# Sparse attention's threshold search: two tiles in one sum, marks from GpSimd, a bound from the mean, a tile that changes engines

**Trace summary.** One profiled execution on the slowest core, in us unless ns is written; L12 is line 12 of the kernel. 1 busy time (PEld: TensorE's weight loads), 2 busy tenths in 40 slices (PEclk: granted clock), 3 DMA queues, 4 the chain that ended last, 5 costly groups with the idle time before them and its releaser, 6 DMA issues. The chain is left out here.

```text
span 13496.0 us, 166156 instructions
## 1 busy us (share of the span) xinstructions
PE 9294.6 (69%) x55802; PEld 5827.8 (43%) x55802; DVE 9115.5 (68%) x15996; ACT 6906.4 (51%) x12024; POOL 3762.2 (28%) x7640
## 2 busy tenths in 40 slices
PE   4555543444544543669998899555699999997777
PEld 4555532333332333334444444454455555554333
DVE  5666637999999998456666666466566666665566
ACT  0010016988888988115555555211366666665444
POOL 6777702322322322420000000111122222222333
PEclk8887855555555555559999999655799999998888
DMA  2333200000000000332222222111000000000433
GB/s 89 97 97 95 87 5 4 3 4 3 3 4 3 3 3 3 86 67 39 36 39 36 37 38 35 31 35 31 12 5 4 6 6 6 6 6 14 82 73 74
DMA packets 490276, 439.76 MB, mean 33 GB/s; under 512 B 335985, under 2 KB 398103, under 8 KB 487143
## 3 DMA queue, kind: packets, MB, share of 16 engines
q1 hardware_dynamic: 440263, 296.62, 10.6%
q0 software_dynamic: 49312, 134.45, 3.3%
HBM read 347.07 MB, written 83.80 MB: 32 GB/s over the span
## 5 line engine op out<-in xcount | busy, mean ns | idle before, releaser
L1190 ACT ACTIVATE cs_junk_a<-cs_s,cs_cand 128x1056 bf16<-128x1056 f32 (+1 forms) x2080 | 2408.9, 1158 | 353.7 <-PEq L54 213.4
L2730 PE MATMUL es_ps_s<-es_qt,es_kz 128*128 128x352 f32 (+1 forms) x6912 | 2218.0, 476 | 95.0 <-issue 50.8
L2644 DVE TENSOR_SCALAR_CACHE_REDUCE es_sc<-es_ps_s 128x1056 f32<-128x1056 f32 (+1 forms) x1152 | 1445.3, 1256 | 995.7 <-PE es_ps_s L2730 995.1
L1137 DVE TENSOR_SCALAR_CACHE_REDUCE cs_junk_d<-cs_s,cs_cand 128x1056 bf16<-128x1056 f32 x1664 | 2082.8, 1306 | 42.6 <-issue 25.0
L1896 ACT ACTIVATE ds_pt<-ds_ps 128x512 f32<-128x512 f32 (+2 forms) x2624 | 1418.7, 567 | 1090.9 <-PE ds_ps L1815 710.1
L1685 DVE TENSOR_REDUCE ds_mx<-ds_ps 128x2 f32<-128x1024 f32 (+3 forms) x1536 | 1422.3, 954 | 664.6 <-PE ds_ps L1654 489.0
L2620 ACT ACTIVATE es_ex<-es_sc,es_nmax 128x1056 bf16<-128x1056 f32 (+1 forms) x1152 | 1352.9, 1174 | 973.7 <-DVE es_sc L2644 969.0
L2730 PEld LDWEIGHTS es_ps_s<-es_qt,es_kz 128*128 128x128 f32 (+1 forms) x6912 | 1284.1, 188 | 878.7 <-issue 179.4
L362 POOL DMA_INDIRECT as_g<-in_fmap,as_idx x1024 | 1205.3, 1177 | 436.2 <-issue 308.4
L1811 PE MATMUL ds_ps<-ds_q,ds_ky 99*128 99x512 bf16 (+4 forms) x5376 | 1024.4, 269 | 159.5 <-issue 108.5
L1037 PE MATMUL cs_ps_s<-cs_eye,cs_s 128*128 128x128 f32 (+1 forms) x1296 | 290.0, 404 | 929.6 <-ACT cs_s L1028 929.6
(11 more groups left out here) (503 smaller groups left out, 16804.3 us busy)
## 6 DMA issues: line engine op xcount, KB each, us to landing
fs_gb_all<-gates_t SPq DMA_DIRECT2D x96, 704.0 KB, 10.3
ds_q<-qk SPq DMA_DIRECT2D x384, 132.0 KB, 3.8
attended<-ds_ot SPq DMA_DIRECT2D x256, 70.1 KB
hs_ot<-attended SPq DMA_DIRECT2D x64, 280.5 KB
as_gq<-in_a_qfeat SPq DMA_DIRECT2D x16, 1024.0 KB
as_g<-in_fmap,as_idx POOLq DMA_INDIRECT x1024
ds_ky<-qk SPq DMA_DIRECT2D x384, 33.0 KB, 3.8
qk<-gs_hi SPq DMA_DIRECT2D x64, 165.0 KB, 2.1
```

What stands on the lines that cost most here:

```text
L1137: dve.tensor_scalar(junk_d[:, t], s[:, of, t], cand[:, of, t:t + 1], None, ALU.is_ge, ALU.add, accum_out=cnt[:, of, t:t + 1]).then_inc(s_c ...
L1190: act.activation(junk_a[0:n, t - ACT_TILES[0][0]], s[0:n, of, t], ACT.Sign, bias=cand[0:n, of, t:t + 1], scale=-1.0, accum_out=cnt[0:n, of ...
L2644: dve.tensor_scalar(sc[0:n, u % NB], ps_s[0:n, u % 2, :, 0:PART], -0.125, None, ALU.mult, ALU.min, accum_out=nmax[0:n, t, h:h + 1]).then_i ...
L2730: last = pe.matmul(ps_s[0:n, u % 2, j, 0:PART], kz[:, p % 2, hh, t // 3, 128 * (t % 3):128 * (t % 3) + n], qt[:, p % 2, j, :], start=True, ...
```

**Starting point.**

| what | value |
|---|---|
| median of 3 runs | 13493.92 us (13491.96 to 13518.09) |
| the profiled execution | 13497.81 us, its span 13496.0 us |
| VectorE busy over the span | 9115.5 us (68%) |
| ScalarE busy | 6906.4 us (51%) |
| GpSimd busy | 3762.2 us (28%) |
| VectorE count of a tile, 128x1056 | 1664 times, 1306 ns |
| VectorE's small update operations, 128x4 | three a round, 165 ns each, starting about 0.2 us apart |
| ScalarE count of a tile | 2080 times, 1158 ns |
| GpSimd's small updates, 128x2 and 128x3 | ten a round, 195 to 292 ns each |

**Computes.**

```python
qkv = x @ W_qkv + b_qkv                      # q, k, v
scores = einsum('bqd,bkd->bqk', q, k) / sqrt(64)
thr = top_k(scores, 528)[0][..., -1:]        # half of 1056
sparse_mask = (scores >= thr)
attn = softmax(scores * sparse_mask, axis=-1)
out = einsum('bqk,bkd->bqd', attn, v) @ W_out + b_out
```

**Change tried.** Lower bound: the pass over each score tile for its minimum is gone. Twice the mean of a row less its maximum is taken instead, with a small slack; the mean comes from the keys' sum (ScalarE's accumulator on a copy it makes anyway) and nine one-column matmuls, and VectorE does some more small operations once a sequence.

Counting: VectorE writes marks of 2048 for tile 0 (bf16), then adds the marks of tile 2 to them in one operation with a sum, so that one sum holds two counts; for the other pair GpSimd makes the marks of tile 1, and VectorE adds tile 3. Tile 4 is counted by VectorE in rounds 0 to 11 and by ScalarE in rounds 12 to 25. VectorE's update now has six small operations. GpSimd makes the marks of round r before it updates ScalarE's candidates of round r.

```diff
-DVE_TILES = (0, 1, 2, 3)
-ACT_TILES = ((4, 5), (6, 7, 8))
+COUPLES = ((2, 0), (3, 1))
+LONE = 4
+HANDED_AT = 12
+def act_tiles(r):
+    return ((5, 6), (7, 8)) if r < HANDED_AT else ((LONE, 5, 6), (7, 8))
...
-            dve.wait_ge(s_sk, t + 1)
-            chain(dve.tensor_reduce(low[0:n, to, t:t + 1], s[0:n, to, t], axis=AX, op=ALU.min))
...
+            for p, (a, b) in enumerate(COUPLES):
+                if p == 0:
+                    dve.tensor_scalar(marks[:, p], s[:, of, b], cand[:, of, b:b + 1], FIELD, ALU.is_ge, ALU.mult).then_inc(s_mk, 1)
+                    dve.wait_ge(s_mk, r + 1)
+                else:
+                    if r < HANDED_AT:
+                        count_lone(dve, of)
+                    dve.wait_ge(s_pm, r + 1)
+                dve.scalar_tensor_tensor(junk_p[:, p], s[:, of, a], cand[:, of, a:a + 1], marks[:, p], ALU.is_ge, ALU.add,
+                                         accum_out=both[:, p:p + 1]).then_inc(s_cp, 1)
+
+        def mark(pool, of, r):
+            b = COUPLES[1][1]
+            if r:
+                pool.wait_ge(s_dc, r)
+            pool.tensor_scalar(marks[:, 1], s[:, of, b], cand[:, of, b:b + 1], FIELD, ALU.is_ge, ALU.mult).then_inc(s_pm, 1)
...
+            dve.wait_ge(s_cp, 2 * (r + 1))
+            chain(dve.tensor_scalar(whole[:], both[:], -float(KEEP), ROUNDER, ALU.add, ALU.add))
+            chain(dve.scalar_tensor_tensor(less[:, 0:2], whole[:], ROUNDER, both[:], ALU.subtract, ALU.subtract))
+            chain(dve.scalar_tensor_tensor(hit[:, of, 0:2], both[:], FIELD * KEEP, rng[:, of, 0:2], ALU.is_ge, ALU.mult))
...
                     for r in range(ROUNDS):
-                        for g, tiles in enumerate(ACT_TILES):
+                        mark(pool, of, r)
+                        for g, tiles in enumerate(act_tiles(r)):
```

More of the change, by code:

```diff
@@ L821 @@
 KEEP = SEQ // 2
+SUMS = 448
 ROUNDS = 26
 PIECE = 352
-DVE_TILES = (0, 1, 2, 3)
-ACT_TILES = ((4, 5), (6, 7, 8))
+COUPLES = ((2, 0), (3, 1))
+LONE = 4
+HANDED_AT = 12
+FIELD = 2048.0
+ROUNDER = 1.5 * 2.0 ** 34
+SLACK = 2.0 ** -13
+def act_tiles(r):
+    return ((5, 6), (7, 8)) if r < HANDED_AT else ((LONE, 5, 6), (7, 8))
 def height(t):
@@ L856, in l0_attention @@
         kt = k.sb("kt", [128, SEQ])
+        ksum = k.sb("ksum", [128, 1])
         v = k.sb("v", [128, 2, NT, C])
@@ L867, in l0_attention @@
         z = k.sb("z", [128, 2, NT])
-        junk_d = k.sb("junk_d", [128, 4, SEQ], BF16)
+        both = k.sb("both", [128, 2])
+        whole = k.sb("whole", [128, 2])
+        less = k.sb("less", [128, 3])
+        mean = k.sb("mean", [128, NT])
+        size = k.sb("size", [128, 2, NT])
+        marks = k.sb("marks", [128, 2, SEQ], BF16)
+        junk_p = k.sb("junk_p", [128, 2, SEQ])
+        junk_d = k.sb("junk_d", [128, SEQ], BF16)
         junk_a = k.sb("junk_a", [128, 5, SEQ], BF16)
@@ L891, in l0_attention @@
         s_sk = k.sem("scores_kept")
-        s_low = k.sem("lowest_scores")
-        s_rng = k.sem("intervals")
-        s_cd = k.sem("dve_counts")
+        s_tot = k.sem("score_sums")
+        s_mk = k.sem("tiles_marked")
+        s_cp = k.sem("pair_counts")
+        s_cl = k.sem("lone_counts")
+        s_dc = k.sem("dve_candidates")
+        s_pm = k.sem("tiles_marked_by_pool")
         s_ca = [k.sem("act_counts_0"), k.sem("act_counts_1")]
@@ L923, in _ @@
                 chain(pool.memset(low[:], 0.0))
+                chain(pool.memset(mean[:], 0.0))
                 chain(pool.memset(cnt[:], 0.0))
@@ L960, in keep_keys @@
             act.wait_ge(s_k, 1)
-            act.activation(kt[:], ps_s[:, 0, :, 0:PIECE], ACT.Copy).then_inc(s_kt, 1)
+            act.activation(kt[:], ps_s[:, 0, :, 0:PIECE], ACT.Copy, accum_out=ksum[:]).then_inc(s_kt, 1)
         def keep_values(act, to):
@@ L973, in keep_scores @@
                               accum_out=top[0:n, to, t:t + 1]).then_inc(s_sk, 1)
-            dve.wait_ge(s_sk, t + 1)
-            chain(dve.tensor_reduce(low[0:n, to, t:t + 1], s[0:n, to, t], axis=AX, op=ALU.min))
         def intervals(dve, chain, to):
+            dve.wait_ge(s_sk, NT)
+            dve.wait_ge(s_tot, 1)
+            twice = 2.0 * 0.125 / SEQ
             chain(dve.tensor_scalar(nshift[:, to], top[:, to], 0.0, -1.0, ALU.max, ALU.mult))
+            chain(dve.tensor_scalar(mean[:, 0:8], ps_m[:, 0, SUMS:SUMS + 8], twice, None, ALU.mult))
+            chain(dve.tensor_scalar(mean[0:TAIL, 8:9], ps_m[0:TAIL, 0, SUMS + 8:SUMS + 9], twice, None, ALU.mult))
+            chain(dve.scalar_tensor_tensor(size[:, 0], top[:, to], -1.0, top[:, to], ALU.mult, ALU.max))
+            chain(dve.scalar_tensor_tensor(size[:, 1], mean[:], -1.0, mean[:], ALU.mult, ALU.max))
+            chain(dve.tensor_tensor(low[:, to], mean[:], top[:, to], ALU.subtract))
+            for i in range(2):
+                chain(dve.scalar_tensor_tensor(low[:, to], size[:, i], -SLACK, low[:, to], ALU.mult, ALU.add))
             chain(dve.tensor_tensor(rng[:, to], top[:, to], low[:, to], ALU.subtract))
@@ L984, in queries, with sums @@
             act.activation(qt[:], ps_s[:, 1, :, 0:PIECE], ACT.Copy).then_inc(s_qt, 1)
+        def sums(pe):
+            pe.wait_ge(s_vk, 1)
+            for t in range(NT):
+                n = height(t)
+                last = pe.matmul(ps_m[0:n, 0, SUMS + t:SUMS + t + 1], qt[:, 128 * t:128 * t + n], ksum[:], start=True, stop=True)
+            last.then_inc(s_tot, 1)
         def head_products(pe, after_tail):
@@ L1010, in head_products @@
                 n = height(t)
+                if t == 2:
+                    sums(pe)
                 if t >= 2:
@@ L1111, in l0_attention, with count_pairs, count_lone, halve @@
         HEAD_AT = NT + 3
+        def count_pairs(dve, of, r):
+            for p, (a, b) in enumerate(COUPLES):
[13 more added lines that the diff above has]
+            pool.tensor_scalar(marks[:, 1], s[:, of, b], cand[:, of, b:b + 1], FIELD, ALU.is_ge, ALU.mult).then_inc(s_pm, 1)
+        def count_lone(dve, of):
+            dve.tensor_scalar(junk_d[:], s[:, of, LONE], cand[:, of, LONE:LONE + 1], None, ALU.is_ge, ALU.subtract,
+                              accum_out=less[:, 2:3]).then_inc(s_cl, 1)
+        def halve(dve, chain, of, r):
+            lone = r < HANDED_AT
+            d = slice(0, 5 if lone else 4)
+            a = slice(2, 5 if lone else 4)
+            dve.wait_ge(s_cp, 2 * (r + 1))
+            chain(dve.tensor_scalar(whole[:], both[:], -float(KEEP), ROUNDER, ALU.add, ALU.add))
+            chain(dve.scalar_tensor_tensor(less[:, 0:2], whole[:], ROUNDER, both[:], ALU.subtract, ALU.subtract))
+            chain(dve.scalar_tensor_tensor(hit[:, of, 0:2], both[:], FIELD * KEEP, rng[:, of, 0:2], ALU.is_ge, ALU.mult))
+            if lone:
+                dve.wait_ge(s_cl, r + 1)
+            chain(dve.scalar_tensor_tensor(hit[:, of, a], less[:, 0:a.stop - 2], -float(KEEP), rng[:, of, a], ALU.is_le, ALU.mult))
+            chain(dve.scalar_tensor_tensor(low[:, of, d], hit[:, of, d], 0.5 ** (r + 1), low[:, of, d], ALU.mult, ALU.add))
+            if r + 1 < ROUNDS:
+                dve.scalar_tensor_tensor(cand[:, of, d], rng[:, of, d], 0.5 ** (r + 2), low[:, of, d], ALU.mult, ALU.add).then_inc(s_dc, 1)
+                dve.wait_ge(s_dc, r + 1)
         def search(b, of, before, more):
@@ L1133, in _ @@
                     chain = Chain(dve, s_chain)
-                    d = slice(0, len(DVE_TILES))
                     for r in range(ROUNDS):
[L1136 to L1143, removed]
+                        count_pairs(dve, of, r)
+                        halve(dve, chain, of, r)
                         if before:
@@ L1163, in _ @@
                     for r in range(ROUNDS):
-                        for g, tiles in enumerate(ACT_TILES):
+                        mark(pool, of, r)
+                        for g, tiles in enumerate(act_tiles(r)):
                             a = slice(tiles[0], tiles[-1] + 1)
                             n = 4 * r
-                            pool.wait_ge(s_ca[g], len(tiles) * (r + 1))
+                            pool.wait_ge(s_ca[g], 2 * (r + 1) + (max(0, r + 1 - HANDED_AT) if g == 0 else 0))
                             pool.tensor_scalar(hit[:, of, a], cnt[:, of, a], 0.0, 0.5 ** (r + 1), ALU.is_le, ALU.mult).then_inc(s_up[g], 1)
@@ L1184, in _ @@
                     for r in range(ROUNDS):
-                        for g, tiles in enumerate(ACT_TILES):
+                        for g, tiles in enumerate(act_tiles(r)):
                             if r:
                                 act.wait_ge(s_up[g], 4 * r)
+                            if (r, g) == (HANDED_AT, 0):
+                                act.wait_ge(s_dc, HANDED_AT)
                             for t in tiles:
                                 n = height(t)
-                                act.activation(junk_a[0:n, t - ACT_TILES[0][0]], s[0:n, of, t], ACT.Sign, bias=cand[0:n, of, t:t + 1], scale=-1.0,
```

(1 more changed line is left out.)

**Predicted.** VectorE's time was taken as the kernel's. Gains of 410 us, less 95 for coupling and 125 for the port, gave 190 us less: 13,300 us, range 13,060 to 13,600.

**Outcome.** Run time went up by 4.7%.

The changed kernel takes 14,134.49 us (median of 4 runs, 14,133.86 to 14,136.31) against 13,496.92 us: a ratio of 1.047, 95% interval 1.045 to 1.049. It is 638 us slower, 1.53 us in each of the 416 rounds of search (16 sequences of 26 rounds).

The account below looks back on a forecast made before the run.

Parts of the forecast that it names:

- VectorE's counting loses 260 us: Search rounds on VectorE: summed pairs, the lone tile in twelve rounds and six updates save 16 x 16 = 260 us.
- The bound from the mean gives 150 us: Each block on VectorE: dropping nine 1.25 us minimum passes, less 1.8 us of new small operations, saves 150 us.
- GpSimd's marks take about 1.1 us: GpSimd's marks in each search round: about 1.1 us, priced by a cast of that width.
- Coupling costs 95 us and the port 125: Search rounds: VectorE's second pair waits for GpSimd's marks, 95 us; port stalls of 0.3 us a round, 125 us.
- The exclusion on the port serialises, 13,640 us: Search rounds, rival: GpSimd's updates and marks lack room, VectorE stands 1.1 us or more, 460 us; chance of slower 0.30.

**Why the prediction was wrong.**

Forecast were 13,300 us, 190 us less; measured were 14,134, 638 us more and outside the range. The main cause is that GpSimd became the engine that sets every round, and its marks are half of what fills it: 3.87 us undisturbed, 4.21 on average. GpSimd was busy for 30% of the search before and for 89% after. With the same marks made by VectorE instead, 0.76 us each, the kernel took 13,364 us, 771 us less than the change and 138 less than the kernel before beside it.

- "VectorE's counting loses 260 us": about right, by two estimates. VectorE's new waits are 1,036 us and the bound gives 188 back; the kernel lost 638, which leaves about 1,036 - 188 - 638 = 210 us for the counting itself. With all marks on VectorE the kernel was 50 us slower than with the bound alone, although the added marks took 317 us (416 of 0.762), which leaves about 267. Marks of 0.75 us undisturbed (forecast 0.7), against 1.31 for a count, and pairs at 1.31 us were priced well.
- "The bound from the mean gives 150 us": measured alone, 188 us. Both gains together, forecast as 410 us, come to 398 or 455 by these estimates.
- "GpSimd's marks take about 1.1 us": this is the step that failed. It was taken from a cast of 1056 columns, one input and no arithmetic, 1.06 us. The comparison and multiplication over the same columns takes 3.87, without the multiplication 2.96. A cast is no price for a tensor-scalar on this engine. The Trainium skill, GPSIMD Engine Reference, section 4.1, calls one-input elementwise work of this engine roughly line-rate; the cast agrees with that and the tensor-scalar, at 3.7 ns a column, does not, and the measurement decides.
- "Coupling costs 95 us and the port 125": coupling is VectorE's wait for marks that stand behind ScalarE's updates, and the port is the forecast's name for what makes GpSimd wait while VectorE runs a two-input operation. Both terms hung on the price of the marks. VectorE waited 1,036 us for marks, 2.49 us a round, where the two terms together are 0.53. GpSimd's round has to hold the marks (4.21 us) and ten small updates (4.04 us), 8.25 us with the gaps still to add, where VectorE needs 4.4 to 5.7 us by the forecast's reckoning without the tail and head work, and was busy for 7.3 us of each early round with it. With the marks cut to half of the columns, 2.29 us, VectorE still waited 429 us and the kernel took 13,505 us, no better than before. Marks of twice the length in the forecast already make nearly twice the 220 us of both terms.
- "The exclusion on the port serialises, 13,640 us", the forecast's way to a slower kernel, in which GpSimd and VectorE's two-input operations run one after the other: the mechanism was there. GpSimd's small updates grew from 2.31 to 4.04 us a round, and with two of VectorE's tiles counted one by one, by one-input operations in place of its marks and one of its two summed pairs, the kernel was 340 us faster although VectorE had more to do. But this rival took over the price of 1.1 us too, and so fell 490 us short. These waits cost little once GpSimd is off the path: with all marks on VectorE they were longest, 4.57 us a round for the small updates, in a kernel faster than before.

The trace of the kernel before had rows that could have warned of the price of the marks, GpSimd's arithmetic on two inputs of 1056 columns and a plain copy on all 128 partitions (count, busy us, mean ns of one):

```profile
L2672 POOL TENSOR_TENSOR es_prod<-es_qt,es_kz 64x1056 f32<-64x1056 f32 x64 | 154.8, 2419 | 1232.4 <-POOLq L54 857.9 <-issue 288.3 <-ACT es_kz L2514 86.2
...
L2919 POOL COPY fs_base<-fs_xn 128x576 f32<-128x576 f32 x16 | 10.6, 663 | 2.0 <-DVE fs_xn L2946 2.0
```

The arithmetic takes 2.42 us, over twice the cast. The copy takes 1.15 ns a column, near the cast's 1.00 on 80 partitions, so the number of partitions is not what makes the marks slow.

What stays open: how much of the 1,036 us would remain with marks of 1.1 us. A straight line through the two lengths measured (4.21 us with 1,036 us of wait, 2.29 us with 429) leads to some 50 us, but the line is an estimate, and nothing that short was run. Nor was the other order tried, in which GpSimd updates ScalarE's candidates first and makes its marks after.

**What to carry to other kernels.**

Before work is given to an engine that looks idle, price it with a row of the same operation kind and size on that engine, and sum that engine's whole round, waits for shared ports included: an engine busy for 30% of the search was at 89% once it made one pass a round. Give it no operation that a faster engine must wait for in every round unless that sum stays well under the other's. And try the parts of a change apart: here one part was worth 188 us, and another lost four times as much.

**What the runs showed of the hardware.**

A GpSimd operation does not hold up VectorE for its whole length. Timeline of the changed kernel (start us, duration us):

```profile
3542.07 3.87 POOL L1170 TENSOR_SCALAR cs_marks<-cs_s,cs_cand 128x1056 bf16<-128x1056 f32 x1
...
3542.12 1.66 DVE L1157 TENSOR_SCALAR cs_marks<-cs_s,cs_cand 128x1056 bf16<-128x1056 f32 x1
...
3543.81 1.32 DVE L1163 SCALAR_TENSOR_TENSOR cs_junk_p<-cs_s,cs_cand,cs_marks 128x1056 f32<-128x1056 f32 x1
```

GpSimd's marks started first and ran until 3545.94. VectorE's marks, 0.75 us undisturbed, took 1.66, so they were held up by 0.9 us and were free about 0.95 us after GpSimd's had begun; the two-input pair after them took its usual 1.32 us, all of it while GpSimd's operation still ran. It is so in every place where VectorE's marks began within 0.95 us after GpSimd's of 3.87 us, 58 in all: free after 0.95 us, to within 4 ns. With half of the columns in GpSimd's marks:

```profile
3311.28 2.07 POOL L1171 TENSOR_SCALAR cs_marks<-cs_s,cs_cand 128x528 bf16<-128x528 f32 x1
...
3311.31 1.22 DVE L1158 TENSOR_SCALAR cs_marks<-cs_s,cs_cand 128x1056 bf16<-128x1056 f32 x1
```

Here VectorE is free after 1.22 + 0.03 - 0.75 = 0.50 us. An estimate from the two: the hold grows by 0.8 ns a column of GpSimd's operation, where the operation itself grows by 3.4.

The other way round the hold is nearly for the whole operation: all 93 marks of GpSimd that began 0.1 us after the start of one of VectorE's pairs took 4.93 to 4.96 us, which is 3.87 and 1.07 of the pair's remaining 1.2. The start is an exception: 382 small one-input updates of GpSimd began within 0.1 us after the start of a pair, and their median is 0.27 us, so that most of them were not held. VectorE's counts with one input hold nobody up: in the kernel before, the 1,510 small two-input updates of GpSimd that lay inside such a count took 0.192 to 0.199 us. The Trainium skill, SBUF — State Buffer, section "Who interferes with whom", says that whoever issues first has the shared port pair for the whole instruction. For VectorE's two-input operations this trace agrees but for that start; for GpSimd's 3.87 us it does not, as VectorE went on after 0.95 us, and the measurement decides.
